# Cross-attention block on one core: score products of 64 rows in pairs, and a new order of the step on TensorE

## The chip, the cores and the metric

One NeuronCore of a Trainium2 chip runs the whole kernel. The metric is the device time in microseconds of one execution, lower is better. The three runs of the kernel before took 188.59, 189.85 and 190.0 us, median 189.85.

## The reference, cut to what matters

16 batches, 256 query rows, 64 context rows, width 128, 16 heads of 8 columns, hidden width 512, all in 32-bit floats:

```python
xq  = layer_norm(x, qn_w, qn_b);  ctx = layer_norm(context, cn_w, cn_b)
q = (xq @ q_w).reshape(B, N, H, D)
k, v = (ctx @ kv_w) split, each (B, M, H, D)
attn = einsum('bnhd,bmhd->bhnm', q, k) * D ** -0.5
attn = where(xa_mask, neg, attn);  attn = softmax(attn, -1)
out = einsum('bhnm,bmhd->bnhd', attn, v).reshape(B, N, C) @ proj_w + proj_b
x = x + out
h = layer_norm(x, n2_w, n2_b)
out = x + gelu(h @ fc1_w + fc1_b, approximate=False) @ fc2_w + fc2_b
```

## The kernel before

All engines are programmed by hand with semaphores; there is no scheduler. Every engine works through its instructions in the order in which they are written, and that order is given by a function `step(i, turn)` on TensorE (lines 1189 to 1233), ScalarE (636 to 676) and VectorE (924 to 942), by `two` on GpSimd (448) and by a loop on SyncE (341 to 350). A step handles several batches at once: it makes the scores of batch i, the numerator and denominator of i-1, the projection of i-2, the products for the maxima of i+2 and q of i+3. Four batches are in work on TensorE at a time. After the last step comes a feed-forward part (`mlp`), which the change leaves alone.

**Slots.** q and k are each split into a high and a low part of fewer mantissa bits, so that a product takes one pass of TensorE. The four combinations (high or low q with high or low k) are stacked in the 128 rows of the tiles `qs` and `ks`: 4 slots of 32 rows, 32 = 4 heads x 8 columns of a group; there are 4 groups of 4 heads. SyncE's DMAs copy q and k into the slots (lines 288 to 317). Slot 0 of k lies in rows 0 to 31, the others in every third row behind it.

**Scores.** GpSimd makes `kbd` from `ks` (line 399): for each of the 4 heads of a group a copy of the keys that is zero in the rows of the other heads, 128 rows x 4 groups x 4 heads x 64 keys. `scores(b, k, turn)` (1082 to 1098) then handles group k: for each pair a of heads a product of 128 rows, 128 stationary columns (2 heads x 64 keys) and 256 moving columns (the queries), and behind it one that adds the negative maximum and the mask (`rsel`, `qm`), both into half a PSUM bank. A bank, `t_bank[k % 2]` (banks 4 and 5), holds a group. ScalarE's `exps` (627) turns a bank into `pt`, 128x512. Scores of group k may only start once the exponentials have emptied the bank of group k-2.

**Maxima.** `scores_for_max` (1060) makes scores with queries in the rows, in four banks of its own, from `km`, which GpSimd makes from rows 0 to 31 of `ks` (391). VectorE reduces each bank (850), TensorE transposes the result (`max_transposed`, 1074), and ScalarE copies it into `qm` (569).

**Numerator and denominator.** `numerator` (1107) multiplies `pt` with the values `vbd` into the first half of bank 6 (`od`), `denominator` (1118) with a 0/1 matrix into its second half; both use four column tiles of 32 columns, `tile_position=(0, R * q)`. ScalarE takes the logarithm of the denominator (563) and the reciprocal from it (565), VectorE's `quotient` (862 to 871) multiplies both halves with it and writes `on`; its third operation is the last that reads bank 6 and raises `on_done`. The numerator of batch b waits for the quotient of b-1:

```python
def numerator(b, par, nd=od, read=None):
    pe.wait_ge(exp_done, 4 * b + 4)
    pe.wait_ge(vbd_done, b + 1)
    wait(pe, on_done, b if read is None else read)
```

VectorE's step begins with `quotient(i - 2)`, then come the four maxima of i+2 with the low part of q between them, `add_residual(i - 2)` and the statistics of rows and of x that fall to this step (`row_stats`, `late_stats`). `late_work` (903) puts the variance or the scales of later rows of x inside the quotient of steps 3, 4, 7 and 8. ScalarE's step is `normalise(i + 3)`, `inverse(i - 2)`, and the four exponentials of batch i with copies between them.

Of the kernel before, what the change touches and what calls it, by code (L numbers as in the profile page):

```python
# [34 lines left out]
P = 128  # L35
B, N, M, C = 16, 256, 64, 128
H = 16
D = C // H
# [20 lines left out]
NCONST = P + NVEC + HG + 2 * R  # L59
# [8 lines left out]
def xattn_block(nc, x, ctx_in, mask, mask_t, weights, consts_in, rows, rsel_in, out):  # L68
    stack = ExitStack()
    with stack:  # L70
# [3 lines left out]
        def sem(name):  # L74
            return stack.enter_context(nc.semaphore(name))
# [9 lines left out]
        vsel = consts[:, P + NVEC + HG:NCONST].rearrange("p (a r) -> p a r", a=2)  # L85
# [45 lines left out]
        kbd = [sb(f"kbd{p}", [P, G, HG, M], F32R) for p in range(2)]  # L131
# [52 lines left out]
        ks_loaded, ks_first = [sem(f"ks_loaded{n}") for n in range(4)], sem("ks_first")  # L184
# [83 lines left out]
        def _(sp):  # L268
# [19 lines left out]
            def slot_rows(s):  # L288

                return slice(0, R) if s == 0 else slice(R + s - 1, P, G - 1)  # L290

            def key_slot(n, part, s):


                cols = slice(256 * n, 256 * n + 256)
                sp.wait_ge((k_hi, k_split)[part], min(n, 2) + 1)
                sp.dma_start(ks[slot_rows(s), :, cols].bitcast(F32), khl[:, part, cols].bitcast(F32))\
                  .then_inc(ks_first if n == 0 and s == 0 else ks_loaded[n], 16)
# [22 lines left out]
            for b in range(2):  # L321
                copy_mask(sp, b, b)
            key_slots(0)
# [5 lines left out]
            copy_mask(sp, 3, 3)  # L329
            key_slots(1, (0,))  # L330
# [10 lines left out]
            for b in range(4, B):  # L341
                if 4 <= b < 12:
                    n, part, s = 1 + b // 4, b % 4 // 2, (0, 2, 1, 3)[b % 4]
                    key_slot(n, part, s)
                if b in (5, 6, 7):
# [29 lines left out]
        def _(pool):  # L375
# [13 lines left out]
            def k_for_max(b, par):  # L389

                nc.gpsimd.tensor_tensor(  # L391
                    km[par][0:R, :, :, :],
                    ks[0:R, :, ds(M * b, M)].bitcast(F32).unsqueeze(2).to_broadcast([R, G, HG, M]),
                    hsel[0:R, :].unsqueeze(1).unsqueeze(3).to_broadcast([R, G, HG, M]), ALU.mult)\
# [28 lines left out]
            pool.wait_ge(ks_first, 16)  # L423
            k_for_max(0, 0)
            k_for_max(1, 1)
            pool.wait_ge(ks_loaded[0], 48)
# [28 lines left out]

            pool.wait_ge(ks_loaded[1], 64)
            two(2)
            pool.wait_ge(v_ready, 2)
            two(4)
            pool.wait_ge(ks_loaded[2], 64)  # L460
# [4 lines left out]
            two(8)  # L465
            pool.wait_ge(ks_loaded[3], 64)
# [32 lines left out]
        def _(act):  # L499
# [127 lines left out]
            def exps(b, k, par):  # L627
                if k == 0:

                    wait(act, od_mm, b - 1)  # L630
                act.wait_ge(t_mm, 4 * b + k + 1)
                nc.scalar.activation(pt[par][:, 2 * k:2 * k + 2, :],  # L632
                                     t_bank[k % 2][:, :].rearrange("p (j n) -> p j n", j=2),
                                     ACT.Exp, scale=SCALE).then_inc(exp_done, 1)

            def step(i, turn):
# [14 lines left out]
                if has(i + 3):  # L651
                    if i in (1, 5, 9):
                        act.wait_ge(scales_ready, 2 + i // 4)
                    normalise(i + 3, 1 - par)
                if has(i - 2):
                    inverse(i - 2)
                for k in range(4):
                    if has(i):
                        exps(i, k, par)
                    if k == 0 and i == 1:  # L660
                        v_copied(2)
                    if k == 0 and has(i + 1):
                        mct_copied(i + 1, (turn + 1) % 4)
                    if k == 0 and has(i + 3):
                        x_copied(i + 3)
                    if k == 1 and has(i + 3):
                        q_high(i + 3, (turn + 3) % 4)
                    if k == 2 and i == 1:
                        v_copied(3)
# [20 lines left out]
            exps(B - 1, 2, 1)  # L690
            h_high(0, 0)
            exps(B - 1, 3, 1)
# [321 lines left out]
        def _(pe):  # L1014
# [67 lines left out]
            def scores(b, k, turn):  # L1082
# [6 lines left out]
                if isinstance(b, int) and b == 0 and k < 2:  # L1089

                    pe.wait_ge(v_ready, 1 + k)
# [81 lines left out]
            def first_step():  # L1173

                scores(0, 0, 0)
                scores(0, 1, 0)
# [5 lines left out]
                scores(0, 3, 0)  # L1182
# [6 lines left out]
            def step(i, turn):  # L1189
# [4 lines left out]
                for k in range(2):  # L1194
                    if has(i):
                        scores(i, k, turn)
# [8 lines left out]
                for k in range(2):  # L1205
# [4 lines left out]
                if has(i + 2):  # L1210
                    scores_for_max(i + 2, 2, ahead)
                if has(i + 3):

                    pe.wait_ge(mct_done, i + 2)
                    project_q(i + 3)
                if isinstance(i, int) and i == 1:
                    values(3)
                if has(i):
                    scores(i, 3, turn)
                if has(i + 2):  # L1220
                    scores_for_max(i + 2, 3, ahead)
                if has(i - 1):
                    numerator(i - 1, 1 - par)
# [70 lines left out]
            scores(B - 1, 1, 3)  # L1294
# [10 lines left out]
            scores(B - 1, 3, 3)  # L1305
# [20 lines left out]
def slot_row(p):  # L1326

    return p if p < R else (p - R) // (G - 1)


def constants():

    ident = np.eye(P, dtype=np.float32)
    hsel = np.zeros((P, HG), np.float32)
    for p in range(P):
        hsel[p, slot_row(p) // D] = 1
# [11 lines left out]
    return ident, hsel, vsel, rsel  # L1348
# [41 lines left out]
```

## Time and profile before

| | |
|---|---|
| runs of the kernel before | 188.59, 189.85, 190.0 us |
| profiled execution, its own time | 189.31 us |
| its span | 187.5 us |
| TensorE products, busy | 171.0 us, 91% of the span |
| weight loads (beside products) | 142.2 us |
| VectorE busy | 126.5 us, 67% |
| ScalarE busy | 124.1 us, 66% |
| GpSimd busy | 99.7 us, 53% |
| granted TensorE clock | 1.00 |

The profile is of one execution. Its times are microseconds from the span's start, and what lies around the span is 1.8 us here. Engines are PE (TensorE), PEld (its weight loads), DVE (VectorE), ACT (ScalarE), POOL (GpSimd) and SP (SyncE, SPq its DMA queue). A product of 32-bit floats is two records in the trace, one of the split type is one. The ends of products are modelled, so distances between starts are the safer measure. Matrix products of all kinds go through one helper and so have one line, 1016; they are told apart by their tiles. The steady steps run from about 40 to 118 us, the feed-forward part from about 129 us.

### The profile page before, as it was taken

Reading aid. Unit: us, or ns where it says so; the run is one execution under the profiler, and the core shown is the slowest. Engines: PE = TensorE matmul, PEld = TensorE weight load, DVE = VectorE, ACT = ScalarE, POOL = GpSimd, SP = SyncE. Lnnn points to the kernel's source line nnn. Section 1 sums busy time; section 2 is a strip of 40 time slices with the busy share of each in tenths; the row PEclk is TensorE's granted clock in tenths of the full one; section 3 lists DMA queues with packets and bytes.
Section 4 is the critical chain, followed back from the end, with each engine's and each line's share of the span. In section 5 each row is a group of like instructions: output and inputs, shape, how many; then the busy total and the mean of one; then the engine's idle time right before and its main releaser. Section 6 shows DMA issues by size and latency. Waiting matters only on the chain.

```text
span 187.5 us, 4360 instructions
## 1 busy us (share of the span) xinstructions
PE 171.0 (91%) x1502; PEld 142.2 (76%) x1502; DVE 126.5 (67%) x380; ACT 124.1 (66%) x258; POOL 99.7 (53%) x83
## 2 busy tenths in 40 slices
PE   0388878899999999999999999999899999999994
PEld 0366667877887698779877877666798998899893
DVE  7996598567998677997789888378888134141111
ACT  4878958678777777887778766746897336426500
POOL 8305799399888679787977767300132202202200
PEclk9999999999999999999999999999999999999999
DMA  4966999897688677668774650000002101102103
GB/s 170 347 177 206 200 196 201 227 220 185 215 205 174 171 191 171 151 159 168 155 206 123 167 144 3 0 3 0 0 0 59 31 25 58 56 0 59 56 0 112
DMA packets 24497, 23.40 MB, mean 125 GB/s; under 512 B 2176, under 2 KB 22912, under 8 KB 24480
## 3 DMA queue, kind: packets, MB, share of 16 engines
q1 hardware_dynamic: 24432, 23.05, 48.8%
q8 instruction: 9, 0.15, 0.4%
q0 software_dynamic: 48, 0.13, 0.3%
q14 instruction: 8, 0.07, 0.1%
HBM read 4.30 MB, written 2.10 MB: 34 GB/s over the span
## 4 chain that ended last, share of the span: by engine, by line
PE 81%; ACT 6%; DVE 6%; DMA 4%; issue 2%; DVEq 0%; SPq 0%; ACTq 0%
PE bank L1016 75%; DMA qm<-qhl 2%; DMA cs<-in_ctx 2%; PE bank L1053 2%; PE bank L1079 2%; PE bank L1242 2%; DVE mc L850 1%; PE bank L1029 1%; ACT pt L632 1%; DVE stats L803 1%; ACT L695 1%; ACT pt L704 1%; DVE qhl L842 1%; ACT qhl L554 1%; DVE cn L814 1%
## 5 line engine op out<-in xcount | busy, mean ns | idle before, releaser
L850 DVE TENSOR_REDUCE mc<-bank 128x8 f32<-128x512 f32 x64 | 40.8, 682 | 2.8 <-PE bank L1016 2.7
L632 ACT ACTIVATE pt<-bank 128x512 f32<-128x512 f32 x64 | 36.6, 596 | 6.4 <-PE bank L1016 6.2
L399 POOL TENSOR_TENSOR kbd<-ks,consts 128x1024 fp32r<-128x1024 f32 x16 | 30.6, 1913 | 12.2 <-PE bank L1016 12.1
L391 POOL TENSOR_TENSOR km<-ks,consts 32x1024 fp32r<-32x1024 f32 x16 | 30.5, 1906 | 11.6 <-DMA ks<-khl 10.4
L1016 PE MATMUL bank<-qs,kbd 128*128 128x256 f32 x128 | 35.7, 307 | 0.6 <-ACT pt L632 0.3
L704 ACT ACTIVATE pt<-bank,b 128x512 f32<-128x512 f32 x32 | 21.7, 690 | 19.3 <-PE bank L1016 19.2
L486 POOL TENSOR_TENSOR cs<-x,row 128x512 f32<-128x512 f32 x8 | 10.3, 1290 | 44.6 <-DVE cn L965 31.7
L1016 PE MATMUL bank<-qm,rsel 128*128 128x256 f32 x128 | 32.2, 280 | 0.0
L1016 PEld LDWEIGHTS bank<-w,pt 128*128 128x128 f32 x256 | 29.7, 192 | 0.6
L1016 PE MATMUL bank<-w,pt 128*128 128x128 f32 x256 | 29.7, 275 | 0.0
L1016 PEld LDWEIGHTS bank<-qs,kbd 128*128 128x128 f32 x128 | 24.1, 188 | 3.8 <-issue 1.7
L1016 PE MATMUL bank<-qs,w1hl 128*128 128x512 f32 x96 | 26.4, 410 | 0.5 <-DVE qs L957 0.5
L1016 PE MATMUL bank<-km,qm 128*128 128x256 f32 x128 | 23.6, 292 | 1.2 <-issue 0.6
L1016 PEld LDWEIGHTS bank<-qm,rsel 128*128 128x128 f32 x128 | 24.2, 189 | 0.1
L1016 PEld LDWEIGHTS bank<-qs,w1hl 128*128 128x128 f32 x96 | 16.8, 189 | 4.0 <-DVE qs L957 0.7
L1016 PEld LDWEIGHTS bank<-km,qm 128*128 128x128 f32 x128 | 18.0, 189 | 2.0 <-issue 1.6
L965 DVE TENSOR_TENSOR cn<-bank,cs 128x512 f32<-128x512 f32 x7 | 4.8, 692 | 20.5 <-PE bank L1016 20.5
L1016 PE MATMUL bank<-pt,vbd 128*32 128x256 f32 x256 | 17.1, 385 | 0.3 <-ACT pt L632 0.3
L1016 PE MATMUL bank<-pt,consts 128*32 128x256 f32 x256 | 16.8, 379 | 0.0
L539 ACT ACTIVATE xn<-xs,shift,rstd 128x128 f32<-128x128 f32 x32 | 13.9, 493 | 0.0
L416 POOL TENSOR_TENSOR vbd<-vraw,consts 128x256 f32<-128x256 f32 x16 | 10.2, 637 | 5.3 <-PE bank L1016 5.3
L563 ACT ACTIVATE lnd<-bank 128x256 f32<-128x256 f32 x16 | 6.2, 385 | 9.6 <-PE bank L1016 8.1
(108 smaller groups left out, 268.7 us busy)
## 6 DMA issues: line engine op xcount, KB each, us to landing
qs<-qhl SPq DMA_DIRECT2D x64, 128.0 KB, 3.2
qm<-maskt SPq DMA_DIRECT2D x16, 256.0 KB, 3.7
ks<-khl SPq DMA_DIRECT2D x16, 128.0 KB, 2.7
qm<-qhl SPq DMA_DIRECT2D x16, 128.0 KB, 3.3
out<-cn SPq DMA_DIRECT2D x7, 256.0 KB, 2.2
xs<-in_x SPq DMA_DIRECT2D x2, 512.0 KB, 6.5
xs<-in_x SPq DMA_DIRECT2D x4, 256.0 KB, 3.6
w<-in_weights SPq DMA_DIRECT2D x3, 256.0 KB, 3.7
```

What stands on the lines that cost most here:

```text
L391: nc.gpsimd.tensor_tensor(km[par][0:R, :, :, :], ks[0:R, :, ds(M * b, M)].bitcast(F32).unsqueeze(2).to_broadcast([R, G, HG, M]), hsel[0:R, ...
L399: nc.gpsimd.tensor_tensor(kbd[par][:, :, :, :], ks[:, :, ds(M * b, M)].bitcast(F32).unsqueeze(2).to_broadcast([P, G, HG, M]), hsel[:, :].u ...
L416: nc.gpsimd.tensor_tensor(vbd[par][:, :, :, :], vraw[:, ds(b, 1), :].rearrange("p o (q r) -> p (o q) r", q=G).unsqueeze(2) .to_broadcast([ ...
L486: nc.gpsimd.tensor_tensor(x1b[par][:, :, :], x1[:, ds(CH * j, CH), :], row[:, 1:2, :].to_broadcast([P, CH, C]), ALU.add).then_inc(x1b_done, 1)
L539: last = nc.scalar.activation(xn[par][:, t, :], xs[:, ds(TB * b + t, 1), :].squeeze(1), ACT.Identity, bias=shift[:, ds(NC + TB * b + t, 1) ...
L563: nc.scalar.activation(lnd[:, :], nd[:, N:2 * N], ACT.Ln).then_inc(ln_done, 1)
L632: nc.scalar.activation(pt[par][:, 2 * k:2 * k + 2, :], t_bank[k % 2][:, :].rearrange("p (j n) -> p j n", j=2), ACT.Exp, scale=SCALE).then_ ...
L704: nc.scalar.activation(gl[par][:, k, :], s_bank[k][:, :], ACT.Gelu, bias=b1[:, k:k + 1])\
L850: nc.vector.tensor_reduce(mc[par][:, t, RX + 8 * half:RX + 8 * half + 8], s_bank[k][:, :].rearrange("p (h m) -> p h m", m=M), AX.X, ALU.ma ...
L965: nc.vector.tensor_tensor(yo[par][:, :, :], t_bank[par][:, :].rearrange("p (t c) -> p t c", t=CH), x1b[par][:, :, :], ALU.add).then_inc(y_ ...
L1016: return nc.tensor.matmul(o, lhsT, rhs, start=start, stop=stop, **kw)
L1053: last = nc.tensor.transpose(xt_bank(b)[:, P * t:P * t + P], xn[par][:, t, :], ident[:, :])
```

## The change

The slot rows are laid out anew: slot s is now every fourth row from s on, so that rows 0 to 63 hold heads 0 and 1 of a group in all four slots, and rows 64 to 127 heads 2 and 3. `kbd` then needs only two copies of the keys, selected by `esel`, and is half as wide. `scores` handles two groups k and k+1 in one call: for each of them two products of 64 rows, one per pair of heads, at tile positions (0, 0) and (64, 0) and into banks 4 and 5, then the two products with `rsel` and `qm`, which stay at 128 rows. It waits until the exponentials have emptied both banks. `exps` writes the halves of a bank to two places of `pt`. The maxima take their keys from a new tile `kb` in rows 0 to 31, loaded by a DMA of its own (`key_bounds`), four in all. And the order in the step changes on TensorE and ScalarE.

```diff
             def slot_rows(s):
-                return slice(0, R) if s == 0 else slice(R + s - 1, P, G - 1)
+                return slice(s, P, G)
...
+            def key_bounds(n):
+
+                sp.wait_ge(k_hi, min(n, 2) + 1)
+                if n >= 2:
+                    sp.wait_ge(km_done, 4 * (n - 1))
+                sp.dma_start(kb[n % 2][:, :, :].bitcast(F32), khl[:, 0, 256 * n:256 * n + 256].bitcast(F32))\
+                  .then_inc(kb_loaded[n], 16)
...
                 nc.gpsimd.tensor_tensor(
                     kbd[par][:, :, :, :],
-                    ks[:, :, ds(M * b, M)].bitcast(F32).unsqueeze(2).to_broadcast([P, G, HG, M]),
-                    hsel[:, :].unsqueeze(1).unsqueeze(3).to_broadcast([P, G, HG, M]), ALU.mult)\
+                    ks[:, :, ds(M * b, M)].bitcast(F32).unsqueeze(2).to_broadcast([P, G, 2, M]),
+                    esel[:, :].unsqueeze(1).unsqueeze(3).to_broadcast([P, G, 2, M]), ALU.mult)\
...
-                if has(i + 3):
-                    if i in (1, 5, 9):
-                        act.wait_ge(scales_ready, 2 + i // 4)
-                    normalise(i + 3, 1 - par)
...
+                    if k == 1 and has(i + 4):
+                        if i in (4, 8):
+                            act.wait_ge(scales_ready, 2 + i // 4)
+                        normalise(i + 4, par)
...
-                wait(pe, exp_done, 4 * b + k - 1)
-                for a in range(2):
-                    o = t_bank[k % 2][:, N * a:N * a + N]
-                    mm(o, kbd[par][:, k, 2 * a:2 * a + 2, :], qs[turn][:, k, :], True, False)
-                    last = mm(o, rsel[:, 2 * k + a, :], qm[turn][:, 0, :], False, True)
-                last.then_inc(t_mm, 1)
+                wait(pe, exp_done, 4 * b + k)
+                for e in range(2):
+                    for a in range(2):
+                        rows = slice(M * a, M * a + M)
+                        mm(t_bank[a][:, N * e:N * e + N], kbd[par][rows, k + e, :, :], qs[turn][rows, k + e, :],
+                           True, False, tile_position=(M * a, 0))
+                    for a in range(2):
+                        last = mm(t_bank[a][:, N * e:N * e + N], rsel[:, 2 * (k + e) + a, :], qm[turn][:, 0, :],
+                                  False, True)
+                        if e == 1:
+                            last.then_inc(t_mm, 1)
```

TensorE's step, before: scores of group 0 and 1, the transposes, two groups for the maxima, scores 2, one for the maxima, q, scores 3, one for the maxima, numerator, denominator, projection. Now: scores of groups 0 and 1 in one call, the transposes, numerator, q, all four groups for the maxima, scores of groups 2 and 3, denominator, projection. In the first step and behind the last the calls of scores are joined likewise, and the copies of v for the later batches move a little.

The lists below are of TensorE's instructions as written. `qs,kbd` and `qm,rsel` are the two products of the scores, `km,qm` the one for the maxima, `xt,wq` makes q, `pt,vbd` is the numerator, `pt,consts` the denominator and `w,on` the projection; `x2` stands for two such in a row, and an instruction with no tiles is a register or branch instruction. Before, the second half of a step read so, from q to the denominator:

```order
L1016 MATMUL bank<-xt,wq 128x256 [waits xt_done,mct_done]
L217 REGISTER_ALU
L1016 MATMUL bank<-qs,kbd 128x256 [waits exp_done]
L1016 MATMUL bank<-qm,rsel 128x256
L1016 MATMUL bank<-qs,kbd 128x256
L1016 MATMUL bank<-qm,rsel 128x256
L1016 MATMUL bank<-km,qm 128x256 [waits s_red]
L1016 MATMUL bank<-km,qm 128x256
L1109 ISA
L1016 MATMUL bank<-pt,vbd 32x256 [waits on_done,vbd_done,exp_done]
L1016 MATMUL bank<-pt,vbd 32x256 x7
L1016 MATMUL bank<-pt,consts 32x256 x8
```

The numerator, with its wait for `on_done`, stood directly ahead of the denominator. In the changed kernel the middle of a step reads so, from the transposed maxima on:

```order
L1100 MATMUL bank<-consts,mc 128x128 [waits x1_done,s_red]
L1100 MATMUL bank<-consts,mc 128x128
L1135 REGISTER_ALU
L1037 MATMUL bank<-pt,vbd 32x256 [waits on_done,vbd_done,exp_done]
L1037 MATMUL bank<-pt,vbd 32x256 x7
L1037 MATMUL bank<-xt,wq 128x256 [waits xt_done,mct_done]
L219 REGISTER_ALU [waits qm_loaded1,km_done]
L1037 MATMUL bank<-km,qm 128x256 [waits s_red]
L1037 MATMUL bank<-km,qm 128x256
```

The numerator has moved ahead of q and of all products for the maxima, with the same three waits. The end of that step, from the last product for the maxima to the projection:

```order
L1037 MATMUL bank<-km,qm 128x256
L1037 MATMUL bank<-qs,kbd 128x256 [waits exp_done]
L1037 MATMUL bank<-qs,kbd 128x256
L1037 MATMUL bank<-qm,rsel 128x256 x2
L1037 MATMUL bank<-qs,kbd 128x256 x2
L1037 MATMUL bank<-qm,rsel 128x256 x2
L1037 MATMUL bank<-pt,consts 32x256 x8
L1037 MATMUL bank<-w,on 128x128 [waits on_done,qlo_done]
```

The denominator has stayed at the end, behind the second call of scores, in which the two kinds of product alternate by twos.

## Rows read from the trace of the kernel before

**Rows 1.** The page, chain that ended last, shares of the span by engine

```profile
PE 81%; ACT 6%; DVE 6%; DMA 4%; issue 2%; DVEq 0%; SPq 0%; ACTq 0%
```

**Rows 2.** Windows, numerator to numerator: length, busy time of each engine, clock, DMA

```profile
82.66:88.89 6.23, 6.23 (x68) 5.04 (x67) 5.09 (x11) 4.77 (x12) 5.11 (x5) 1.00 0.69 149
```

**Rows 3.** Timeline of TensorE, one step: start, duration, operation, count

```profile
88.89 1.07 PE L1016 MATMUL bank<-pt,vbd 128*32 128x256 f32 x16
89.77 1.05 PE L1016 MATMUL bank<-pt,consts 128*32 128x256 f32 x16
90.75 0.71 PE L1016 MATMUL bank<-w,on 128*128 128x128 f32 x4
...
91.42 0.28 PE L1016 MATMUL bank<-qm,rsel 128*128 128x256 f32 x1
91.54 0.28 PE L1016 MATMUL bank<-qs,kbd 128*128 128x256 f32 x1
...
92.25 0.38 PE L1053 MATMUL bank<-consts,xn 128*128 128x128 f32 x2
92.47 0.38 PE L1079 MATMUL bank<-consts,mc 128*128 128x128 f32 x2
...
93.86 0.62 PE L1016 MATMUL bank<-xt,wq 128*128 128x256 f32 x2
...
94.44 0.28 PE L1016 MATMUL bank<-qm,rsel 128*128 128x256 f32 x1
...
95.12 1.07 PE L1016 MATMUL bank<-pt,vbd 128*32 128x256 f32 x16
```

**Rows 4.** Timeline, denominator of batch 7 to the release of bank 6

```profile
83.55 1.05 PE L1016 MATMUL bank<-pt,consts 128*32 128x256 f32 x16
...
84.66 0.38 ACT L563 ACTIVATE lnd<-bank 128x256 f32<-128x256 f32 x1 [0.48 <-PE bank L1016]
...
85.08 0.42 ACT L565 ACTIVATE rden<-lnd 128x256 f32<-128x256 f32 x1
85.27 0.42 DVE L858 TENSOR_TENSOR x<-x,bank 128x256 f32<-128x256 f32 x1 [0.51 <-PE bank L1016]
...
86.47 0.42 DVE L870 SCALAR_TENSOR_TENSOR on<-dr,bank 128x256 f32<-128x256 f32 x1
```

**Rows 5.** Timeline of VectorE, the other work ahead of that release

```profile
49.12 0.18 DVE L767 TENSOR_REDUCE bank<-stats 128x8 f32<-128x16 f32 x1
...
50.13 0.41 DVE L870 SCALAR_TENSOR_TENSOR on<-dr,bank 128x256 f32<-128x256 f32 x1
...
54.48 0.17 DVE L782 TENSOR_SCALAR bank<-var 128x8 f32<-128x8 f32 x1
...
55.88 0.41 DVE L870 SCALAR_TENSOR_TENSOR on<-dr,bank 128x256 f32<-128x256 f32 x1
...
91.95 1.26 DVE L876 BATCH_NORM_STATS2 stats<-x 128x6 f32<-128x128 f32 x6
```

**Rows 6.** Timeline of TensorE, end of a scores call and the denominator behind it

```profile
123.84 0.28 PE L1016 MATMUL bank<-qm,rsel 128*128 128x256 f32 x1
124.05 1.07 PE L1016 MATMUL bank<-pt,consts 128*32 128x256 f32 x16
```

**Rows 7.** Timeline of ScalarE, step 13

```profile
113.81 0.62 ACT L674 ACTIVATE w1hl<-w 128x512 fp32r<-128x512 f32 x1
```

**Rows 8.** The page, group of kbd; timeline of SyncE's queue, first ks slots

```profile
L399 POOL TENSOR_TENSOR kbd<-ks,consts 128x1024 fp32r<-128x1024 f32 x16 | 30.6, 1913 | 12.2 <-PE bank L1016 12.1
...
13.20 2.57 SPq L297 DMA_DIRECT2D ks<-khl  x4
```

**Rows 9.** Timeline, copy of v in step 1, first and last numerator of the steps

```profile
34.04 0.60 ACT L581 ACTIVATE vraw<-bank 128x512 f32<-128x512 f32 x1 [0.76 <-PE bank L1016]
...
38.61 1.07 PE L1016 MATMUL bank<-pt,vbd 128*32 128x256 f32 x16
...
118.93 1.07 PE L1016 MATMUL bank<-pt,vbd 128*32 128x256 f32 x16
```

More of the change, by code:

```diff
@@ L130, in xattn_block @@
         qs = [sb(f"qs{p}", [P, G, N], F32R) for p in range(4)]
-        kbd = [sb(f"kbd{p}", [P, G, HG, M], F32R) for p in range(2)]
+        kbd = [sb(f"kbd{p}", [P, G, 2, M], F32R) for p in range(2)]
+        kb = [sb(f"kb{p}", [R, G, 4 * M], F32R) for p in range(2)]
         vbd = [sb(f"vbd{p}", [P, G, 2, R], F32) for p in range(2)]
@@ L183, in xattn_block @@
             sem("cn_ready"), sem("ct_tr"), sem("ct_ready"), sem("ct_twice"), sem("k_mm"), sem("k_hi"), sem("k_split"))
-        ks_loaded, ks_first = [sem(f"ks_loaded{n}") for n in range(4)], sem("ks_first")
+        ks_loaded, kb_loaded = ([sem(f"ks_loaded{n}") for n in range(4)], [sem(f"kb_loaded{n}") for n in range(4)])
         wk_ready, wv_ready, cshift_ready, cn1_ready = sem("wk_ready"), sem("wv_ready"), sem("cshift_ready"), sem("cn1_ready")
@@ L297, in key_slot @@
                 sp.dma_start(ks[slot_rows(s), :, cols].bitcast(F32), khl[:, part, cols].bitcast(F32))\
-                  .then_inc(ks_first if n == 0 and s == 0 else ks_loaded[n], 16)
+                  .then_inc(ks_loaded[n], 16)
+            def key_bounds(n):
[4 more added lines that the diff above has]
+                  .then_inc(kb_loaded[n], 16)
             def key_slots(n, parts=(0, 1)):
@@ L322, in _ @@
                 copy_mask(sp, b, b)
+            key_bounds(0)
             key_slots(0)
@@ L329, in _ @@
             copy_mask(sp, 3, 3)
+            key_bounds(1)
             key_slots(1, (0,))
@@ L344, in _ @@
                     key_slot(n, part, s)
+                if b in (6, 10):
+                    key_bounds(2 + b // 10)
                 if b in (5, 6, 7):
@@ L631, in exps @@
                 act.wait_ge(t_mm, 4 * b + k + 1)
-                nc.scalar.activation(pt[par][:, 2 * k:2 * k + 2, :],
+                first = 4 * (k // 2) + k % 2
+                nc.scalar.activation(pt[par][:, first:first + 3:2, :],
                                      t_bank[k % 2][:, :].rearrange("p (j n) -> p j n", j=2),
@@ L650, in step @@
                     return
-                if has(i + 3):
-                    if i in (1, 5, 9):
-                        act.wait_ge(scales_ready, 2 + i // 4)
-                    normalise(i + 3, 1 - par)
+                if i == 1:
+                    act.wait_ge(scales_ready, 2)
+                    normalise(4, 0)
                 if has(i - 2):
@@ L1193, in step @@
                     return
-                for k in range(2):
-                    if has(i):
-                        scores(i, k, turn)
+                if has(i):
+                    scores(i, 0, turn)
                 if isinstance(i, int) and i == 1:
@@ L1204, in step @@
                     max_transposed(i + 1, 1 - par)
-                for k in range(2):
+                if isinstance(i, int) and i == 1:
+                    values(3)
+                if has(i - 1):
+                    numerator(i - 1, 1 - par)
+                if has(i + 3):
+                    pe.wait_ge(mct_done, i + 2)
+                    project_q(i + 3)
+                for k in range(4):
                     if has(i + 2):
@@ L1209, in step @@
                     scores(i, 2, turn)
[L1210 to L1221, printed above, removed]
                 if has(i - 1):
-                    numerator(i - 1, 1 - par)
                     denominator(i - 1, 1 - par, 0)
@@ L1326, in slot_row @@
 def slot_row(p):
-    return p if p < R else (p - R) // (G - 1)
+    return p // G
 def constants():
@@ L1334, in constants @@
     hsel = np.zeros((P, HG), np.float32)
+    for p in range(R):
+        hsel[p, p // D] = 1
+    esel = np.zeros((P, 2), np.float32)
     for p in range(P):
-        hsel[p, slot_row(p) // D] = 1
+        esel[p, slot_row(p) // D % 2] = 1
     vsel = np.zeros((P, 2, R), np.float32)
```

34 lines of the change are left out of this document (17 added, 17 removed).

## The prediction

> **What bounds the kernel now.** I read the chain of waits first: TensorE holds 81% of it [rows 1]. Then the windows: between two numerators, 82.66 to 88.89 us, TensorE is busy for all 6.23 us, ScalarE for 4.77, VectorE for 5.09, GpSimd for 5.11 [rows 2]. So in the steady steps only TensorE has no slack, and a product saved there would be time saved, as long as nothing else becomes late. The timeline of TensorE then gives the parts of one step [rows 3]. Products of 256 columns in one pass follow each other every 0.116 us (91.42 to 91.54, 0.12 with rounding; seven from 91.42 to 92.25 make 0.118). A numerator or a denominator, 16 records in column tiles of 32, takes 0.88 us (88.89 to 89.77), and one with the change of tiling behind it 0.98 (89.77 to 90.75). Last I looked at what becomes of a denominator: the logarithm on ScalarE, the reciprocal, and three operations on VectorE, of which the last frees bank 6 [rows 4]. The denominator of batch 7 starts at 83.55, the logarithm at 84.66, the reciprocal at 85.08, VectorE adds the residual at 85.27, and the last operation starts at 86.47 and takes 0.42: 3.34 us from the denominator's start to the free bank. Today the next numerator starts at 88.89, 2.0 us later than that, so all of it is hidden.
>
> **Part 1, the products.** A call of scores for two groups had 8 products, now 4 of 128 rows and 4 of 64 rows in two pairs. If a pair takes the time of one, 6 x 0.116 stand for 8 x 0.116: 0.23 us less a call, 0.46 a step. No row of this kernel has products of 64 rows. The near rows are the column tiles: 16 records of 256 columns in 0.88 us are 0.055 each, so four tiles do run together [rows 3]. From below a pair costs one product, from above two (0.23 more a call). I take one.
>
> What changes the tiling costs something: the last product of a scores call starts at 123.84, the denominator, which waits for nothing, at 124.05. That is 0.21, of which 0.116 is the product: 0.09 for the change [rows 6]. Each call of scores now goes from 128 rows to 64 and back twice, 4 changes; bounds are 0 and 0.16 each (a product lasts 0.28 and the next starts after 0.116 [rows 3]; an emptied array would show the difference). I take 0.09 and so 0.36 a call, against 0.23 saved. The numerator and the denominator also stand apart now, two more changes a step, 0.18.
> By the Trainium skill, "TensorEngine Tiling (Array Packing)", section Tiling Modes, a change of the tiling mode drains the engine while another tile of the same mode does not; the column rows agree with 0.09, and this is the rule that speaks against the change. Its page "TensorE: Matmul & The Clock Gate", Part 3, has tiles in different row groups start some 4 ns apart, so a pair would cost one product; no run here shows that yet. By the first rule the total is the 211 below, without it 205.
>
> **Part 2, the order on TensorE.** The numerator of i-1 stood last in step i. It now stands in its middle, ahead of the q projection and the four score products for the maxima, while its denominator stays at the end of the step. Its wait is unchanged: it wants bank 6 free of i-2, and the denominator of i-2 is at the end of the step before. So the 3.34 us now lie on a ring: denominator, ScalarE, VectorE, next numerator, q, maxima products, scores, next denominator. What TensorE has to do from the denominator's start to the numerator is 0.98, the projection and scores (to 91.42 - 0.116 = 91.30, 1.53 from 89.77), 0.70 for the call, 0.44 for the two pairs of transposes (92.25 to 92.69, twice the 0.22 from 92.25 to 92.47): 2.7, or 3.0 with the changes. 3.34 is more, so TensorE waits there, in every step, and the wait's release is what counts.
>
> The other half of the ring, S, from numerator to denominator: 0.98; then what was between the transposes and the numerator (92.69 to 95.12, 2.43: eight maxima products, q, two score groups, one change of tiling) less 0.23; then 0.36: 3.54. A signal from VectorE to TensorE takes about 0.07 (estimate). So a plain step is 3.54 + 0.07 + 3.34 = 6.95 us for 6.23: 0.72 more where 0.46 were to be saved.
>
> **What VectorE does ahead of bank 6's release** was hidden as well and now is not, since VectorE works in order [rows 5]: six row statistics (1.26, with a gap 1.28) after batches 8, 9, 10, four in 11 and four statistics of x after batches 1, 4, 5 (0.90 each, two thirds of six and the gap); two in 12 (0.5); inside the quotient the late variance (49.12 to 50.13, 1.01) in batches 1 and 5 and the late scales (54.48 to 55.88, 1.40) in 2 and 6. Sum: 3.8 + 0.9 + 2.7 + 0.5 + 2.0 + 2.8 = 12.7 us. In batch 12 ScalarE's copy of w1hl (0.62) stands before the logarithm [rows 7].
>
> **The other edits.** GpSimd's kbd has half the columns, 1.91 us for 128x1024 become about 1.0; GpSimd waited 12.1 us in total for TensorE there, so this is worth nothing [rows 8]. Four more DMAs of the kb tile cost SyncE's queue 0.64 each (2.57 for four [rows 8]); the first stands where the first ks stood, and the others go ahead of slots that are wanted a step or more later: nothing, at most 0.6 at the start. normalise moves behind q_high on ScalarE and lets the logarithm go first: it fits in before the exponentials, which now need both banks anyway. The first step: scores waits for both v copies, 0.3 later and 0.2 shorter: nothing.
>
> **The sum**, over thirteen rings from numerator 0 to numerator 13, which take 80.3 us now (38.61 to 118.93) [rows 9]: 13 x (3.54 + 0.07 + 3.34) = 90.4; + 12.7; + 0.6; - 0.5 because step 13 has no q (93.86 to 94.44 less one product [rows 3]): 103.2, so +22.9. Numerator 0 starts earlier: step 1 begins as before, the v copy ends at 34.64 [rows 9], then values 3 (about 0.9), its copy (0.6) and signals give 36.3 for 38.61: -2.3. After numerator 13, the scores and denominator it is now ahead of: +1.3. In the tail scores moves ahead of the last numerator, -0.8, and eight changes of tiling, +0.7: 0. Together +21.9. The profiled execution took 189.3 us with a span of 187.5, and the median of the runs is 189.85: 211.2, say 211.
>
> **Rivals.**
> - Row tiles change free of cost: 17 calls (thirteen in the rings, four at the ends) x 0.36 = 6.1 less, 205. For it: nothing but that no row shows this change; against it the 0.09 of the column tiles. 20%.
> - The pair does not run together (the change does not do what it says), 17 x 0.23 = 3.9: 215; or an emptied array each time (0.07 x 68 = 4.8): 216. 20%.
> - The other side, faster: bank 6 is free before the numerator wants it. That decides from a denominator-to-release time under 2.7 us. Then a step is 6.23 - 0.46 + 0.18 = 5.95, thirteen save 3.6, and with the ends about 4: 185. Against it: 3.34 is the shortest of the trace, and nothing in the change shortens it. 5%.
> - Bank 6 free in time but the changes of tiling cost 0.09: 5.95 + 0.72 = 6.67 a step, +5.7, with the ends +6.5: 196. This is what is left if my ring is mostly hidden. 10%.
>
> **How the numbers follow.** Forecast 45% at 211, 20% at 205, 20% at 215 to 216, 10% at 196, 5% at 185. The range 203 to 218 holds the first three and two more us on top for ScalarE's seeds and a late DMA. A measurement tells about 1% from no change here. Faster 0.05, within 1% 0.02, slower 0.93.
>
> **What would show it.** Right: waits of TensorE on VectorE's last quotient operation before the numerators, 0.3 to 0.6 us in plain steps and 1.2 to 2.2 in batches with statistics; steps near 7.0 and up to 8.9 us; VectorE and ScalarE busy as before but a smaller share. Row tiles: two products of 64 rows with starts under 0.02 us apart, and a gap of about 0.09 before the next product of 128 rows; a gap of 0.12 between the two of a pair would mean no overlap. Wrong altogether: no wait at the numerator, steps of 6.0.

## The result, and the profile after

The changed kernel takes 226.4 us (median of 4 runs, 224.87 to 228.33) for 189.93 before: a ratio of 1.191, interval 1.181 to 1.200. It is slower, as forecast, but by 36.5 us where 21 were forecast, and it lies outside the range of 203 to 218. The profiled execution took 226.25 us with a span of 224.5, 37.0 more than the span before. Medians here and below are of all runs of a kernel, and a run with a lower mean clock takes longer (228.33 us at 0.962 here, 226.25 at 0.985).

The page of the kernel after; first the busy time of each engine, then the granted clock in 40 slices of the span, then the chain that ended last:

```profile
PE 194.1 (86%) x1502; PEld 144.6 (64%) x1502; DVE 127.2 (57%) x380; ACT 125.0 (56%) x258; POOL 87.1 (39%) x83
...
PEclk9999999999699999996999999999999999999999
...
PE 43%; DVE 7%; ACT 3%; issue 1%; DVEq 0%; ACTq 0%
```

VectorE and ScalarE do what they did, in a longer span. TensorE is busy longer although it has fewer product times to fill, and in two places its clock is lower. The shares of the chain add up to 54% of the span, because it is followed back only to 99 us. Of what it covers TensorE has four fifths, about as before [rows 1], and VectorE 13% where it had 6%. The waits of the kernel after, who for whom, total, times, longest:

```profile
POOL kbd L413 <- PE bank L1037: 62.2, 14, 6.7
...
PEld bank L1037 <- ACT pt L650: 13.2, 13, 2.0
...
PE bank L1037 <- DVE on L891: 12.3, 11, 1.8
```

The last row is the new wait: eleven of the thirteen numerators that follow a denominator in the steps wait for `on`, the third operation of the quotient, that frees bank 6. The two behind the denominators of batches 3 and 7 wait for nothing. One step of the kernel after, timeline of TensorE, answers to [rows 3]:

```profile
128.45 1.07 PE L1037 MATMUL bank<-pt,vbd 128*32 128x256 f32 x16 [1.14 <-DVE on L891]
129.45 0.70 PE L1037 MATMUL bank<-xt,wq 128*128 128x256 f32 x2
129.80 1.29 PE L1037 MATMUL bank<-km,qm 128*128 128x256 f32 x8
131.02 0.38 PE L1037 MATMUL bank<-qs,kbd 64*128 64x256 f32 x2
131.34 0.50 PE L1037 MATMUL bank<-qm,rsel 128*128 128x256 f32 x2
131.76 0.38 PE L1037 MATMUL bank<-qs,kbd 64*128 64x256 f32 x2
132.08 0.50 PE L1037 MATMUL bank<-qm,rsel 128*128 128x256 f32 x2
132.50 1.07 PE L1037 MATMUL bank<-pt,consts 128*32 128x256 f32 x16
133.51 0.71 PE L1037 MATMUL bank<-w,on 128*128 128x128 f32 x4
134.15 0.39 PE L1037 MATMUL bank<-qs,kbd 64*128 64x256 f32 x2
...
135.56 0.38 PE L1074 MATMUL bank<-consts,xn 128*128 128x128 f32 x2
135.78 0.38 PE L1100 MATMUL bank<-consts,mc 128*128 128x128 f32 x2
137.29 1.07 PE L1037 MATMUL bank<-pt,vbd 128*32 128x256 f32 x16 [1.14 <-DVE on L891]
```

The step is 8.84 us (128.45 to 137.29) for 6.23 before: 4.05 from the numerator to its denominator, 4.79 from there to the next numerator. The pair of 64 rows is one row of 0.38 us for both products, but 0.32 pass from a pair to the product behind it (131.02 to 131.34), where two products without a change of tiling are 0.116 apart. The other half of the same step, the engines between the denominator and the numerator, answers to [rows 4, 5]:

```profile
132.50 1.09 ACT L650 ACTIVATE pt<-bank 128x512 f32<-128x512 f32 x2 [1.17 <-PE bank L1037]
...
133.64 0.39 ACT L580 ACTIVATE lnd<-bank 128x256 f32<-128x256 f32 x1
134.06 0.42 ACT L582 ACTIVATE rden<-lnd 128x256 f32<-128x256 f32 x1
...
134.25 0.42 DVE L879 TENSOR_TENSOR x<-x,bank 128x256 f32<-128x256 f32 x1 [0.95 <-PE bank L1037]
134.71 1.26 DVE L897 BATCH_NORM_STATS2 stats<-x 128x6 f32<-128x128 f32 x6
...
136.73 0.42 DVE L891 SCALAR_TENSOR_TENSOR on<-dr,bank 128x256 f32<-128x256 f32 x1
137.00 0.59 ACT L650 ACTIVATE pt<-bank 128x512 f32<-128x512 f32 x1
```

The logarithm starts 1.14 us behind the denominator's start, the six row statistics stand between the residual and the quotient, and the numerator starts 0.14 behind the last operation's end (137.15). VectorE had the time for the statistics elsewhere: it is idle before the maxima, 33.8 us in total:

```profile
DVE mc L871 <- PE bank L1037: 33.8, 14, 5.1
```

### The profile page after: what moved, and what is told of

It reads as the page before. It is cut to its first block, busy times and chain, and to the rows that moved or that the text cites. A ratio compares the mean times of both kernels' runs of the same rounds, so it can differ in the third digit from the quotient of the medians.

```text
span 224.5 us, 4366 instructions
## 1 busy us (share of the span) xinstructions
PE 194.1 (86%) x1502; PEld 144.6 (64%) x1502; DVE 127.2 (57%) x380; ACT 125.0 (56%) x258; POOL 87.1 (39%) x83
## 4 chain that ended last, share of the span: by engine, by line
PE 43%; DVE 7%; ACT 3%; issue 1%; DVEq 0%; ACTq 0%
PE bank L1037 42%; DVE stats L897 2%; PE bank L1260 1%; DVE on L891 1%; DVE x L879 1%; DVE bank L886 1%; DVE dr L887 1%; ACT L716 1%; ACT pt L725 1%; ACT pt L650 0%; ACT rden L582 0%; ACT lnd L580 0%; DVE qs L978 0%; ACT qs L705 0%; DVE cn L996 0%
## 5 line engine op out<-in xcount | busy, mean ns | idle before, releaser
L871 DVE TENSOR_REDUCE mc<-bank 128x8 f32<-128x512 f32 x64 | 40.7, 683 | 33.8 <-PE bank L1037 33.8
L413 POOL TENSOR_TENSOR kbd<-ks,consts 128x512 fp32r<-128x512 f32 x16 | 16.6, 1040 | 62.2 <-PE bank L1037 62.2
L405 POOL TENSOR_TENSOR km<-kb,consts 32x1024 fp32r<-32x1024 f32 x16 | 30.4, 1904 | 11.9 <-DMA kb<-khl 7.1
L1037 PE MATMUL bank<-pt,vbd 128*32 128x256 f32 x256 | 17.8, 395 | 13.1 <-DVE on L891 12.3
L1037 PE MATMUL bank<-qs,kbd 64*128 64x256 f32 x128 | 24.7, 383 | 1.5 <-ACT qm L586 1.1
L1037 PEld LDWEIGHTS bank<-qm,rsel 128*128 128x128 f32 x128 | 19.2, 189 | 8.3 <-issue 0.2
L1037 PE MATMUL bank<-km,qm 128*128 128x256 f32 x128 | 22.0, 318 | 0.5 <-DMA qm<-qhl 0.5
L1037 PEld LDWEIGHTS bank<-pt,vbd 128*32 128x32 f32 x256 | 7.8, 110 | 18.4 <-ACT pt L650 11.5
L1037 PEld LDWEIGHTS bank<-qs,kbd 64*128 64x128 f32 x128 | 12.1, 184 | 11.5 <-issue 2.5
L571 ACT ACTIVATE qhl<-bank 128x256 fp32r<-128x256 f32 x16 | 6.2, 384 | 18.2 <-PE bank L1037 18.0
L879 DVE TENSOR_TENSOR x<-x,bank 128x256 f32<-128x256 f32 x16 | 6.7, 420 | 13.0 <-PE bank L1037 13.0
```

Of the source, the lines that this page charges most:

```text
L405: nc.gpsimd.tensor_tensor(km[par][0:R, :, :, :], kb[b // 4 % 2][:, :, M * (b % 4):M * (b % 4) + M].bitcast(F32).unsqueeze(2).to_broadcast( ...
L413: nc.gpsimd.tensor_tensor(kbd[par][:, :, :, :], ks[:, :, ds(M * b, M)].bitcast(F32).unsqueeze(2).to_broadcast([P, G, 2, M]), esel[:, :].un ...
L571: nc.scalar.activation(qhl[turn % 2][:, 0, :], misc[:, 0:N], ACT.Copy).then_inc(qhi_done, 1)
L871: nc.vector.tensor_reduce(mc[par][:, t, RX + 8 * half:RX + 8 * half + 8], s_bank[k][:, :].rearrange("p (h m) -> p h m", m=M), AX.X, ALU.ma ...
L879: nc.vector.tensor_tensor(x1[:, ds(TB * b, TB), :], x1[:, ds(TB * b, TB), :], pj[:, 0:N].rearrange("p (t c) -> p t c", t=TB), ALU.subtract ...
L1037: return nc.tensor.matmul(o, lhsT, rhs, start=start, stop=stop, **kw)
```

## The experiments

Nine kernels, each timed beside the kernel before on the same chip. Two numbers are read from each profile: the time from a numerator to its denominator and from there to the next numerator, by the starts on TensorE. "Plain" is the step whose denominator is of batch 3, with no statistics on VectorE behind it, "with six" those of batches 8 to 10, with six row statistics; steps at the lower clock are left out. The "two changes" are changes of tiling, from products of 128 rows to 64 or back.

| kernel | median us | numerator to denominator | to the next, plain | to the next, with six |
|---|---|---|---|---|
| before | 189.3 to 190.9 | - | - | - |
| changed kernel | 226.4 | 4.06 | 3.58 | 4.79 |
| numerator alone moved back | 227.1 | steps of 8.62 in all | | |
| old products, numerator early | 216.2 | 3.51 | 3.71 | 4.79 |
| all rows, no change of tiling | 216.5 | 3.52 | 3.51 | 4.79 |
| two changes of tiling a call | 220.2 | 3.68 | 3.51 | 4.79 |
| statistics behind the quotient | 220.7 | 4.06 to 4.20 | 3.58 | 3.58 |
| old order | 212.4 | steps of 7.70 in all | | |
| old order, all rows | 194.0 | steps of 6.59 | | |
| old order, two changes | 200.7 | steps of 6.90 | | |
| the same, pair in one tile | 208.9 | steps of 7.38 | | |

**The numerator alone moved back.** Theory 1 is the ring through the quotient; its rival that the new products cost it all.

```diff
-                if has(i - 1):
-                    numerator(i - 1, 1 - par)
...
                 if has(i - 1):
+                    numerator(i - 1, 1 - par)
                     denominator(i - 1, 1 - par, 0)
```

> The changed kernel with the numerator moved back, directly ahead of its denominator; the paired products stay. Theory 1 (the ring through the denominator, ScalarE, VectorE's quotient and the next numerator sets the step): the ring is cut, TensorE's own work sets the step, which in the profile after was 4.06 us from numerator to denominator and 3.58 from there to the numerator where nothing was waited for, less two changes of tiling of 0.09: 7.46 us, up to 7.9 if the second call of scores then waits for the exponentials, for a mean of 8.80 now. Thirteen of them: 12 to 17 us less, 209 to 214 us, and no wait of TensorE on VectorE's quotient is left. Theory 2 (the new products and their changes of tiling cost it all, the order costs nothing): 224 to 228, within 1% of the changed kernel.

Measured 227.09 us (223.49 to 228.15), ratio 1.200 (1.192 to 1.207). By its number this is theory 2, and my expectation missed. Its trace says something else; timeline of all engines around one q, steady step:

```profile
105.90 0.38 PE L1074 MATMUL bank<-consts,xn 128*128 128x128 f32 x2
106.04 0.60 ACT L650 ACTIVATE pt<-bank 128x512 f32<-128x512 f32 x1 [1.21 <-PE bank L1037]
106.12 0.38 PE L1100 MATMUL bank<-consts,mc 128*128 128x128 f32 x2
106.66 0.37 ACT L586 ACTIVATE qm<-bank 16x256 fp32r<-16x256 f32 x1
107.06 0.38 ACT L563 ACTIVATE xt<-bank 128x256 f32<-128x256 f32 x1
...
107.59 0.67 PE L1037 MATMUL bank<-xt,wq 128*128 128x256 f32 x2 [1.09 <-ACT xt L563]
```

No numerator waits for the quotient now: the ring is cut. But q stands directly behind the transposes, and its input comes from ScalarE behind an exponential (which, with joined calls, can't start before the whole call is done) and the copy of the maxima. TensorE waits 1.09 us there in every step, 8.62 in all, and the numerator had covered this wait. So the experiment moved one wait into another, and the same time was no proof of theory 2. The two old-order runs below give q its cover back.

**The old products with the early numerator**, the other corner of the same cross.

```diff
                     max_transposed(i + 1, 1 - par)
+                if isinstance(i, int) and i == 1:
+                    values(3)
+                if has(i - 1):
+                    numerator(i - 1, 1 - par)
                 for k in range(2):
...
                 if has(i - 1):
-                    numerator(i - 1, 1 - par)
                     denominator(i - 1, 1 - par, 0)
```

> The kernel before, with all its products of 128 rows, but with the numerator (and in step 1 the last values and their copy) where the changed kernel has it, behind the transposed maxima. Theory 1 (ring): a plain step takes 0.98 + 2.43 from numerator to denominator, 3.34 to the free bank and 0.07: 6.8 us, and the statistics, late variance and scales of 12.7 us add to them: 13 x 6.8 + 12.7 is 101 for 80.3 between the first and the last numerator: 207 to 213 us. Theory 2 (order harmless): 188 to 192.

Measured 216.24 us, ratio 1.140 (1.132 to 1.148): theory 1, and 3 us above its range. Moving the numerator, one group of 16 records, costs 26 us, with no other part of the change but the place of the last values in step 1. One step of it, TensorE:

```profile
104.59 1.07 PE L1016 MATMUL bank<-pt,vbd 128*32 128x256 f32 x16 [0.60 <-DVE on L870]
...
110.82 0.38 PE L1079 MATMUL bank<-consts,mc 128*128 128x128 f32 x2
112.89 1.07 PE L1016 MATMUL bank<-pt,vbd 128*32 128x256 f32 x16 [1.68 <-DVE on L870]
```

**All rows in one product, in the new order.**

```diff
-                        mm(t_bank[a][:, N * e:N * e + N], kbd[par][rows, k + e, :, :], qs[turn][rows, k + e, :],
-                           True, False, tile_position=(M * a, 0))
+                        mm(t_bank[a][:, N * e:N * e + N], kbd[par][:, k + e, :, :], qs[turn][:, k + e, :],
+                           True, False)
```

> The changed kernel, but the score products run over all 128 rows instead of 64 at a tile position, so that no change of tiling and no pair is left in the scores; the scores so computed mix two pairs of heads (this part of the computation is changed). Its calls of scores should take 0.93 us as before. Theory A (each change between 64 and 128 rows costs 0.2 us, and the pair does overlap): 0.5 us less for each of 17 calls that count, 8 us, and perhaps the three stretches with a lower clock go, 5 more: 213 to 218 us, still with waits on the quotient. Theory B (what makes the call slow is not the change of tiling): the call stays near 1.4 us and the time within 2 us of 226.

Measured 216.47 us, ratio 1.143 (1.137 to 1.149): theory A. From numerator to denominator 3.52 us for 4.05, so a call with pairs costs 0.53 more than one without, although it has two product times fewer if a pair takes the time of one product (the last run shows that it does): four changes cost 0.53 + 0.23 = 0.76, 0.19 each. From denominator to numerator nothing moved (4.79), since that half is the quotient's. Stretches at the lower clock are there too, so the pairs don't make them.

**Two changes a call instead of four.** The products with `rsel` open the first group and close the second, so that both pairs stand together.

```diff
+                bias(0, True)
                 for e in range(2):
                     for a in range(2):
                         rows = slice(M * a, M * a + M)
                         mm(t_bank[a][:, N * e:N * e + N], kbd[par][rows, k + e, :, :], qs[turn][rows, k + e, :],
-                           True, False, tile_position=(M * a, 0))
+                           e == 1, e == 0, tile_position=(M * a, 0))
+                bias(1, False)
```

> The changed kernel with the products of a scores call in another order, same results: the two with rsel of the first group open it, then come both pairs of 64 rows, then the two with rsel of the second group; two changes between 64 and 128 rows a call for four. If a change costs 0.2 us, a call takes 1.0 us for 1.42 and the kernel 17 x 0.4 = 7 us less, 217 to 221. If a change costs 0.09 as the column tiles show and the rest of the slow call has another cause: 1.24 us and 3 us less, 222 to 225.

Measured 220.18 us, within the first range. From numerator to denominator 3.68, 0.37 less for two changes, again 0.19 each. The other call of the step shows the same. From the projection to the transposes it was 2.06 us in the changed kernel (71.69 to 73.75) and is 1.66 here (69.78 to 71.44), 0.40 less. By its own products alone it is only 0.22 shorter, since one change has moved from ahead of the call into it.

**The row statistics behind the quotient.**

```diff
                 if has(i - 2):
                     quotient(i - 2, par)
+                if 10 <= i <= B - 2:
+                    row_stats(i - 3)
+                    late_rows(i - 1)
...
-                if i >= 9:
-                    row_stats(i - 2)
```

> The changed kernel, with VectorE's row statistics of steps 9 to 13 moved behind the quotient of the next step, so that they no longer stand between a denominator and the release of bank 6; the same results. Ring theory: from denominator to numerator the five rings of batches 8 to 12 take 4.79 three times, 4.41 and 4.02 us in the changed kernel; without the statistics they fall to what TensorE itself needs, 3.5 to 3.6 us: 3.6 + 0.8 + 0.5 = about 4.9 us less, 220 to 223 us. Rival (VectorE's other work is not in the way, the changes of tiling set the step): within 1.5 us of 226.

Measured 220.74 us, ratio 1.164 (1.154 to 1.175), within the range. The steps with six statistics fall from 4.79 to 3.58 us between denominator and numerator, which is what TensorE needs itself. VectorE's work is the same; only its place costs. The clock isn't the reason: at a mean clock of 0.984 two runs took 220.37 and 221.12 us, where the changed kernel took 226.25 at 0.985. Timeline of VectorE, one step:

```profile
114.23 0.42 DVE L879 TENSOR_TENSOR x<-x,bank 128x256 f32<-128x256 f32 x1 [0.95 <-PE bank L1040]
114.57 0.43 DVE L886 TENSOR_TENSOR bank<-bank,rden 128x256 f32<-128x256 f32 x1
114.91 0.41 DVE L887 TENSOR_TENSOR dr<-bank,rden 128x256 f32<-128x256 f32 x1
115.42 0.42 DVE L891 SCALAR_TENSOR_TENSOR on<-dr,bank 128x256 f32<-128x256 f32 x1
115.76 1.25 DVE L897 BATCH_NORM_STATS2 stats<-x 128x6 f32<-128x128 f32 x6
```

**The old order with the new products**: maxima products, q, the second call, numerator, denominator.

```diff
-                if has(i - 1):
-                    numerator(i - 1, 1 - par)
...
+                for k in range(4):
+                    if has(i + 2):
+                        scores_for_max(i + 2, k, ahead)
                 if has(i + 3):
 
                     pe.wait_ge(mct_done, i + 2)
                     project_q(i + 3)
-                for k in range(4):
-                    if has(i + 2):
-                        scores_for_max(i + 2, k, ahead)
```

> The changed kernel with the order on TensorE brought back as far as joined calls allow: the four products for the maxima, then q, the second call of scores, numerator, denominator. The run with the numerator alone moved back cut the ring but each step then waited 1.09 us for the copy of x ahead of q. Theory: with both waits gone TensorE's own work sets the step, 7.46 us, up to 7.9 if the second call waits for the exponentials, for 8.6: 216 to 220 us by that run (about 225 in its profiled execution), that is 7 to 12 us less. Rival: some third wait takes their place and the time stays at 223 or more.

Measured 212.37 us, ratio 1.116 (1.105 to 1.126): 4 us below my range and 14.0 below the changed kernel. That corrects the first run: with the new products as they are, the order is worth 14 us, in two waits that cover each other.

**The same with all rows**, so that of the change the joined calls are left, with the four products for the maxima in one row ahead of q, ScalarE's new order and the new key tile.

> The order of the run before this one, with the score products over all 128 rows (two pairs of heads are mixed, so the scores are not the reference's): only the joined calls of scores and the place of the maxima products are left of the change. If joining costs nothing: steps of 6.2 us, 188 to 192 us. If the second call waits for the exponentials of both banks (ScalarE needs 0.6 + 0.4 + 0.4 + 0.6 us behind the first call, TensorE has 0.44 + 0.93 + 0.43 us of other work): 0.4 to 0.7 us a step, 194 to 200 us.

Measured 194.03 us, ratio 1.023 (1.016 to 1.030), at the lower edge of the second range. Steps of 6.59 us for 6.23. The wait is not where I had put it: the second call is not late, q is. Timeline of a step, all engines:

```profile
96.62 0.38 PE L1074 MATMUL bank<-consts,xn 128*128 128x128 f32 x2
96.76 0.60 ACT L650 ACTIVATE pt<-bank 128x512 f32<-128x512 f32 x1 [0.66 <-PE bank L1037]
96.84 0.38 PE L1100 MATMUL bank<-consts,mc 128*128 128x128 f32 x2
96.98 1.19 PE L1037 MATMUL bank<-km,qm 128*128 128x256 f32 x8
97.39 0.38 ACT L586 ACTIVATE qm<-bank 16x256 fp32r<-16x256 f32 x1
...
97.78 0.39 ACT L563 ACTIVATE xt<-bank 128x256 f32<-128x256 f32 x1
98.06 0.59 ACT L650 ACTIVATE pt<-bank 128x512 f32<-128x512 f32 x1
98.31 0.67 PE L1037 MATMUL bank<-xt,wq 128*128 128x256 f32 x2
```

The eight maxima products need 0.93 us from about 97.0 and q starts 98.31, 0.14 behind the end of the copy of x at 98.17. That copy is late because the first exponential starts at 96.76, after the call, where in the kernel before it started in its middle. This is read from the trace; no run takes that wait away.

**The old order with two changes a call** (the `bias` form above), the fastest version with pairs.

> The same order with the paired products of 64 rows, but with two changes of tiling a call instead of four; the reference's results. By 0.19 us a change (from the runs with all rows and with two changes) a call takes 0.16 us more than one of 128 rows, so a step 0.3 us more than in the run with all rows: 3 to 5 us above that run. It beats the kernel before only if joining were worth more than that: not expected; 195 to 206 us.

Measured 200.73 us, ratio 1.057 (1.049 to 1.065). Steps of 6.90: 0.31 more than with all rows, and 0.80 less than with four changes a call, for four changes a step: 0.20 each.

**The pair in one tile.** The same kernel with `rows = slice(0, M)` and `tile_position=(0, 0)` for both products of a pair.

> The kernel of the last run (old order, two changes a call), but all products of 64 rows in rows 0 to 63 at tile position (0, 0), so that two of them cannot run beside each other; the changes of tiling are the same, and the scores of the second pair of heads are not the reference's. If the pairs ran together until now, each of the 4 pairs of a step now costs 0.116 us more: steps of 7.36 us for 6.90, 7 to 9 us more, 208 to 210 us. If they never overlapped: 199 to 202 us.

Measured 208.91 us, ratio 1.103 (1.092 to 1.114), within the first range. Steps of 7.38 for 6.90, 0.48 for four pairs: 0.12 each, one product time. The products of 64 rows, timeline of TensorE, first of this kernel, then with pairs in two tiles; the records are of four products, the second number is from the first's start to the last's end:

```profile
103.03 0.74 PE L1037 MATMUL bank<-qs,kbd 64*128 64x256 f32 x4
103.70 0.50 PE L1037 MATMUL bank<-qm,rsel 128*128 128x256 f32 x2
```

```profile
97.91 0.50 PE L1037 MATMUL bank<-qs,kbd 64*128 64x256 f32 x4
98.34 0.51 PE L1037 MATMUL bank<-qm,rsel 128*128 128x256 f32 x2
```

In one tile 0.67 us pass to the next product, in two 0.43. So in two tiles the pairs do overlap. In the changed kernel too the two records of a pair together last as long as one: 0.38 us from the first's start to the last's end (131.02), where one record lasts 0.38.

## Why the forecast had the side right and the size wrong

**The ring through the quotient: right in its place and near in size, and shown.** The wait stands where it was said to (11 waits, 12.3 us), though not in every step, and the half from denominator to numerator came out at 3.5 to 5.42 us by kind of step: 58.7 us over the thirteen where 57.6 were forecast. The 1.0 us between is made of a signal of 0.14 us where 0.07 was estimated (0.8 over eleven waits), ScalarE's seeds in steps 3 and 7, and TensorE's own 3.58 in the plain steps of batches 3 and 7, less about 0.5 in batch 12, where ScalarE's copy and VectorE's statistics were added up but run beside each other. TensorE's own work from denominator to numerator had been put at 3.0 us; with the dearer changes it is longer there than the path to the free bank, so in these two steps the ring goes through TensorE alone. That the order costs that much by itself is shown by the old products with the early numerator, and that VectorE's other work is part of it by the statistics moved. What I had not seen is that q has a wait of its own behind it, which the moved numerator happened to cover.

**The price of a change between 128 and 64 rows: the step that failed.** The prediction took 0.09 us a change from the column tiles, with 0.16 as upper bound from a product's length. Four comparisons give 0.19 to 0.20. A call of scores then costs 0.53 us more than one without pairs, not 0.13, and the ring's half from numerator to denominator is 4.05 to 4.2 and not 3.54. Over the thirteen rings that is 7.1 us: 5.6 in the calls of scores, by comparison with the run with all rows, and 1.5 that this run has too, as its half is 3.52 where 3.41 was worked out without the calls' changes. At 0.1 us more for each of the 68 changes that the prediction counted, the forecast would have been 218, the edge of its range; the terms below took the time past it.

The mistake was in the reading of [rows 6]. The 0.09 is only what stands ahead of the first product behind a change. About 0.1 more follows between the first product and the second. Two products with `rsel` last 0.50 us together behind a pair, and 0.40 where nothing changes; first the changed kernel, then the run with all rows:

```profile
131.34 0.50 PE L1037 MATMUL bank<-qm,rsel 128*128 128x256 f32 x2
```

```profile
106.17 0.40 PE L1037 MATMUL bank<-qm,rsel 128*128 128x256 f32 x2
```

The kernel before had that second part as well, behind its column tiles: a projection right behind a denominator lasts 0.71 us (90.75 in [rows 3]), and in the tail one behind the scores lasts 0.61:

```profile
121.84 0.61 PE L1016 MATMUL bank<-w,on 128*128 128x128 f32 x4
```

So leaving the column tiles costs 0.10 ahead of the projection and 0.10 in it, 0.20 together, as much as a change to or from 64 rows. The numerator, which now stands apart and has q behind it, pays that too, and it was counted at 0.09. The upper bound of 0.16, worked out from the time a product is in the array, was no bound.
By the Trainium skill, "TensorEngine Tiling (Array Packing)", section Tiling Modes, a change of mode drains the engine. The runs agree in that every change costs time, but the 0.16 us of an emptied array, as estimated from the rows, is less than the 0.2 measured. What else happens in it stays open.

**The granted clock: not in the prediction.** In the profile before, it was 1.00 throughout. Windows of the kernel after, from numerator to denominator, one such half at the lower clock and one at the full; the last three numbers are the clock, the DMA share and GB/s:

```profile
56.09:61.66 5.57, 5.57 (x35) 4.01 (x35) 2.81 (x5) 1.16 (x4) 0.00 (x0) 0.69 0.38 104
66.63:70.69 4.06, 4.06 (x34) 2.83 (x34) 2.01 (x4) 1.25 (x5) 0.00 (x0) 1.00 0.10 34
```

From 58 to 60 us the clock is at 0.50, 1.2 GHz for 2.4. It fell after TensorE had waited 1.77 us ahead of the numerator at 56.09, and a second time after the wait of 1.33 us at 101.39 (that half takes 5.65 us); after waits as long ahead of 66.63 (1.34) and 92.36 (1.77) it did not fall. The two stretches cost 1.5 and 1.6 us, 3.1 together. Kernels with fewer waits have such stretches as well, and the profile with the statistics moved has none, though it has waits of the same length, so they come and go. What makes the clock fall stays open.

**The ends.** Numerator 0 starts at 39.06 us where 36.3 was forecast. The first scores start at 27.11 for 26.20: the DMA of kb (0.63 us of the queue) stands ahead of the others, and the first maxima products waited 0.5 us for their queries. The first call of step 0 is 0.45 longer. Behind the second, ScalarE's exponentials start only when the whole call is done (31.61), and the copy of the maxima, for which step 1 waits 1.07 us, comes behind two of them. So step 1 begins 2.0 us later (33.92 for 31.95), and from there to numerator 0 it is 0.8 more, of which 0.5 are again a call of scores. In the run with all rows numerator 0 starts at 37.86, so 1.2 of the 2.8 us are the changes of tiling. I had costed the queue and the first step at nothing. From numerator 13 to the feed-forward part 0.8 us more than forecast, and 0.4 behind it.

The account: 21.9 forecast, + 7.1 (changes of tiling in the rings) + 3.1 (clock) + 1.0 (the other half) + 2.8 (start) + 0.8 (tail) + 0.4 = 37.1, for 37.0 in the spans.

**The saved product time: right.** Pairs cost one product, shown by the run in one tile, and it is worth 0.46 us a step as worked out.

**The parts of the change, by medians.** In the old order joining the calls, with the small edits that come with it, costs 4.8 us (194.0 for 189.3), pairs with two changes 6.7 more, the other two changes a call 11.6 more, and the new order 14.0 more: 226.4. The parts don't add freely: in the new order the pairs cost 9.9 us and not 18.3, since half of their price is hidden beside the quotient.

The rival that the pairs don't run together gave 215 and falls; that of free changes falls; both cases in which bank 6 is free in time fall. None of the versions beats the kernel before: even at two changes a call, four changes a step cost 0.8 us for 0.46 saved.

## What to carry to other kernels

Before an instruction is moved ahead in an in-order queue, follow the semaphore that it waits for to whoever raises it, and ask whether the work now between the two is at least as long as that path; here 3.34 us were hidden by accident of order, together with everything that another engine did meanwhile. When a move is undone and the time stays, look in the trace whether the same wait is gone or a second one took its place before the theory is dropped. When a price is read from a trace, follow the row until the products are back at their usual distance; the gap ahead of the first one was only half of it here. Small tiles pay only if many of them stand between two changes of tiling: at 0.2 us a change and 0.12 us a saved product, four pairs in a row are the least that could pay.

## What the runs showed of the hardware

- A change between products of 128 rows and of 64 rows costs 0.19 to 0.20 us, in either direction: about 0.09 ahead of the first product behind it and about 0.1 between the first and the second. Going back from column tiles of 32 columns costs as much (0.10 ahead of a projection and 0.10 in it).
- Two products of 64 rows in the two row tiles and into two banks take the time of one: a pair in one tile takes 0.12 us more than a pair in two, where products follow each other every 0.116 us.
- A wait of TensorE of 1.3 to 1.8 us was followed twice by 3 to 4 us at half the clock (behind 56.09 and 101.39), and in two other cases, as long, by none.
